# Another latency and a bound on early transposes in the planned order of a pairwise-interaction kernel

### What does this kernel compute?

```python
e = jnp.stack([tbl_0[ids[:, 0]], ..., tbl_31[ids[:, 31]]], axis=1)   # 2048 x 32 x 64
idx_i, idx_j = np.triu_indices(32, k=1)
left = jnp.einsum('bpd,pde->bpe', e[:, idx_i, :], W)                 # W: 496 x 64 x 64
z = jnp.sum(left * e[:, idx_j, :], axis=-1)                          # 2048 x 496
h = jnp.concatenate([z, dense_ctx], axis=1)                          # 2048 x 512
h = jnp.maximum(h @ W_top1 + b_top1, 0.0)                            # 512 x 512
h = jnp.maximum(h @ W_top2 + b_top2, 0.0)                            # 512 x 256
y = h @ W_top3
```

### What does the change do?

The latency that the plan reckons behind TensorE goes from 0.25 to 0.1 us, in each place where it stood. A turn that isn't needed yet may now be put in when VectorE is over 1.5 us behind (before: 1.8), but only while fewer turns have been made than `TURN_BY` allows: a line that rises by 16 over the steps of a block. Turns that a step needs at once are made as before. No instruction's shape changes; their order and the place of waits do.

```diff
-LAG = 0.25
+def TURN_BY(t, i):
+    return PAIRS * (t + (i + 8) / STEPS[t]) + 2
...
     def take(wide):
         nonlocal act, side
-        act = max(act, pe + LAG) + 0.2 + wide / 1200
+        act = max(act, pe + 0.1) + 0.2 + wide / 1200
         side = act + 0.1
...
-                elif may_turn() and side <= pe and behind > 1.8:
+                elif may_turn() and side <= pe and behind > 1.5 and len(turned) < TURN_BY(t, i):
                     turn(where)
...
-            start, k = max(dve, pe + 0.86 + LAG), CSTART[t] + far
+            start, k = max(dve, pe + 0.96), CSTART[t] + far
...
-                sum_dve(where, CSLOTS, pe + LAG)
-                dve = max(dve, pe + LAG) + (2 * WIDE[t] + 66) / 960
+                sum_dve(where, CSLOTS, pe + 0.1)
+                dve = max(dve, pe + 0.1) + (2 * WIDE[t] + 66) / 960
```

More of the change, by code:

```diff
@@ L351, in schedule @@
                 pe += 0.858
-                sum_dve(where, CSLOTS, pe + LAG)
+                sum_dve(where, CSLOTS, pe + 0.1)
                 if mirror >= MSLOTS:
                     dve = max(dve, folded[(mirror - MSLOTS) // 2] + 0.1)
-                dve = max(dve, pe + LAG) + 1.137
+                dve = max(dve, pe + 0.1) + 1.137
                 if mirror % 2:
@@ L363, in schedule @@
                 sum_act(where, 1, CSLOTS - 1)
-                sum_dve(where, CSLOTS - 1, pe + LAG)
+                sum_dve(where, CSLOTS - 1, pe + 0.1)
                 k = CSTART[t] + far
```

### What does the profiler show before the change?

One profiled execution on the slowest core, in us unless ns is written; L12 is line 12 of the kernel. 1 busy time (PEld: TensorE's weight loads), 2 busy tenths in 40 slices (PEclk: granted clock), 3 DMA queues, 4 the chain that ended last, 5 costly groups with the idle time before them and its releaser, 6 DMA issues. The chain is left out here.

```text
span 799.3 us, 16168 instructions
## 1 busy us (share of the span) xinstructions
PE 760.0 (95%) x4468; PEld 324.2 (41%) x4468; DVE 651.5 (82%) x769; ACT 605.3 (76%) x4620; POOL 573.1 (72%) x628
## 2 busy tenths in 40 slices
PE   2788899999999999999999999999999999999998
PEld 1455444444433333333334444443434433334333
DVE  1477788989986788899898888888887999999960
ACT  1456387898867786888899888889885787978942
POOL 6777777777777777777777777777777728778830
PEclk9999999999999999999999999999999999999999
DMA  4771221111122121111222121111123100100010
GB/s 133 210 255 28 54 47 28 47 28 28 48 54 54 28 53 28 28 28 28 56 54 54 27 55 27 27 28 27 27 55 80 28 11 1 27 2 1 2 29 1
DMA packets 27435, 36.45 MB, mean 46 GB/s; under 512 B 10608, under 2 KB 13856, under 8 KB 27344
## 3 DMA queue, kind: packets, MB, share of 16 engines
q0 software_dynamic: 16384, 16.81, 10.0%
q1 hardware_dynamic: 10672, 18.50, 7.9%
q10 hardware_dynamic: 288, 0.10, 0.0%
HBM read 26.97 MB, written 0.01 MB: 34 GB/s over the span
## 5 line engine op out<-in xcount | busy, mean ns | idle before, releaser
L911 ACT ACTIVATE cprods<-cprods 128x64 f32<-128x64 f32 x2236 | 535.3, 244 | 12.5 <-DVE cprods L1008 12.1
L911 ACT ACTIVATION_READ_ACCUMULATOR cprods<-cprods 128x1 f32 x2236 | 424.4, 190 | 0.0
L646 POOL DMA_INDIRECT raw<-in_tbl,idx x352 | 332.9, 946 | 108.3 <-issue 105.5
L999 DVE TENSOR_TENSOR prods<-left,x 128x1024 f32<-128x1024 f32 (+2 forms) x328 | 313.7, 983 | 62.9 <-PE left L732 50.6
L731 PE MATMUL left<-x,w 64*128 64x512 f32 (+2 forms) x656 | 274.7, 524 | 7.7 <-DVE cprods L1008 6.4
L1008 DVE TENSOR_TENSOR cprods<-left,kept 128x1024 f32<-128x1024 f32 x192 | 233.6, 1220 | 50.8 <-PE left L746 45.5
L732 PE MATMUL left<-x,w 64*128 64x512 f32 (+2 forms) x656 | 275.0, 524 | 0.0
L745 PE MATMUL left<-w,x 64*128 64x512 f32 x384 | 205.1, 619 | 2.7 <-DVE cprods L1008 1.4
L746 PE MATMUL left<-w,x 64*128 64x512 f32 x384 | 205.4, 620 | 0.0
L646 POOL DMA_INDIRECT kept<-in_tbl,idx x160 | 151.5, 947 | 51.8 <-issue 48.5
L731 PEld LDWEIGHTS left<-x,w 64*128 64x128 f32 x656 | 110.1, 191 | 139.3 <-issue 77.9
(11 more groups left out here) (47 smaller groups left out, 398.9 us busy)
## 6 DMA issues: line engine op xcount, KB each, us to landing
mixed<-x SPq DMA_DIRECT2D x48, 128.0 KB
raw<-in_tbl,idx POOLq DMA_INDIRECT x352
w<-in_w_pairs SPq DMA_DIRECT2D x5, 768.0 KB, 5.6
kept<-in_tbl,idx POOLq DMA_INDIRECT x160, 2.4
mixed<-x SPq DMA_DIRECT2D x16, 96.0 KB
w<-in_w_pairs SPq DMA_DIRECT2D x2, 640.0 KB, 4.0
w<-in_w_top SPq DMA_DIRECT2D x1, 1024.0 KB
w<-in_w_pairs SPq DMA_DIRECT2D x2, 448.0 KB, 3.2
```

What stands on the lines that cost most here:

```text
L646: pool.indirect_dma_start(rows, None, tables[2 * n + h], bass.IndirectOffsetOnAxis(ap=idx[:, i:i + 1], axis=0),).then_inc(landed, 16)
L911: last = nc.scalar.activation(one, one, ACT.Copy, accum_out=cz[:, c:c + 1])
L999: nc.vector.tensor_tensor(prods_both(q, wide), left_both(u, wide), by, ALU.mult).then_inc(prods_ready, 1)
```

### How fast was the old version?

| | before |
|---|---|
| median of 3 runs | 799.58 us (799.55 to 801.06) |
| profiled execution | 801.06 us, span 799.3 us |
| TensorE matmul busy | 760.0 us, 95% |
| VectorE busy | 651.5 us, 82% |
| ScalarE busy | 605.3 us, 76% |
| GpSimd busy | 573.1 us, 72% |
| mean granted TensorE clock | 0.995 |

### What happened to the run time?

Change in run time: +0.55%.

The kernel with the change takes 804.98 us (median of 5 runs, 804.64 to 805.58) against 801.06 us for the kernel before on the same chip (799.55 to 801.59): ratio 1.0055, 95% interval 1.0044 to 1.0066. It is slower by some 4 us. The profiled execution took 805.22 us, its span 803.4 us; the span before was 799.3 us.

What follows compares the result with a forecast made beforehand. The prediction took TensorE to set the pace, sharing the limit with VectorE from 650 to 750 us. Its terms, 3 - 1 + 0.5, made about +2 us, so 801.8 us, with a range of 797.0 to 807.5.

Steps and rivals of the forecast that it cites:

- Only waits and gaps can change, no work: Whole kernel: no matmul, multiply or copy added or removed, so only waits and gaps at changes of kind can change.
- The bound delays turns, which hold up the gathers, and TensorE waits 3 us more for raw rows: Gather chain: raw slots freed later by bounded transposes add a third to 9.3 us of raw-row waits, about 3 us.
- The example of the first block: First block, step 40: the new bound allows only 16 x 48/88 + 2, so 10 of 16 transposes.
- The lower threshold gives back about 1 us: Threshold 1.5 for 1.8 lets other transposes go earlier and gives back perhaps 1 us.
- The latency of 0.25 fits the trace better; 0.1 costs 0.5 us: Jobs following a copy may wait 0.15 us; some ten places make 1 us, half of it hidden.
- The sum of +2 us: Whole kernel: 3 - 1 + 0.5, about +2 us, slower.
- the term of 3 us: TensorE's added waits for raw rows because the bound on transposes frees the raw slots later: about 3 us.
- The other side: Evenly spread transposes starve VectorE less before bursts: 797 us; chance of faster by over 0.2% given as 0.28.

### Why was the prediction right in direction and short by half?

**The main cause.** The changed kernel is slower by 0.55% because the bound on early turns, planned together with the latency of 0.1 us, takes away what the latency alone wins in blocks 2 and 3. The bound holds only for turns that stand alone, so the plan puts them right ahead of bursts of sums instead. The latency of 0.1 alone left the time where it was (800.63 us against 800.1, ratio 1.0003), with blocks 2 and 3 in 368.5 us where they had taken 372.9; forbidding turns to stand alone in these two blocks, and nothing else, made them 374.5 us and the kernel 804.43 (ratio 1.0048). With the whole change they took 374.1 us, and the kernel has 1.0055. TensorE is then away from VectorE's work for 2.44 us at one such place, and VectorE waited 56.2 us between 228 and 596 us where it waited 50.5 with the latency alone. The last block starts 3.2 us later than before, of 4.1 us in all; in the last block itself GpSimd's late folds cost no more than about 1 us (with one of six adds left out of each fold the ratio was 1.0044). The lower threshold has no part in it: with the bound, both thresholds give the same order of instructions.

**How far this is shown.** That turns at bursts cost 6 us against the latency alone is shown by that run. That they are the whole difference to the kernel before isn't. The kernel before took 372.9 us for blocks 2 and 3, only 1.2 less than with the whole change, and its VectorE waited 53.6 us between 228 and 596 us. The other 2.0 us of the 3.2 lie in blocks 0 and 1, where kernels of one and the same order differ by 1.7. And without any bound, with the threshold of 1.5, when only 4 turns in each of blocks 2 and 3 stand at bursts, these blocks also took 374.1 us and the kernel 802.83 (ratio 1.0041, 1.0025 to 1.0056, against 1.0044 to 1.0066 with the bound). So taking the bound out of the change does not clearly bring the time back, and bunching is one way to lose what the latency alone wins, not the only one.

**Point by point.**

- *Only waits and gaps can change, no work.* Right: both traces have 16168 instructions, and most of the time lost lies in waits between TensorE and VectorE.
- *The bound delays turns, which hold up the gathers, and TensorE waits 3 us more for raw rows.* The bound was the larger part of the cost, but this mechanism is wrong, and it is the step that failed. GpSimd's waits for transposes did grow, from 2.5 to 4.5 us, and its last gather started 1.85 us later. But TensorE's waits for raw rows fell from 9.3 to 5.8 us. They go with the latency: 5.6 to 6.8 us in all kernels planned with 0.1, with or without the bound, and 8.1 to 10.4 in those with 0.25. The example of the first block doesn't hold either: in that block the order is the same with the bound and without it (14 turns by step 40, where the prediction had the bound allow 10), and only 2.9 of the 9.3 us of waits stood there. The prediction read the bound as a rule on all optional turns and missed the branch that adds a turn to a burst without asking for the bound.
- *The lower threshold gives back about 1 us.* Wrong. With the bound it changes no place in the order. Without the bound it costs: 802.83 us against 800.63 for the latency alone.
- *The latency of 0.25 fits the trace better; 0.1 costs 0.5 us.* The reading stands: VectorE started 0.27 us after TensorE was free before the change, 0.29 after it. By itself the cost is nil: a ratio of 1.0003, 0.0009 either way. In its trace blocks 0 and 1 got longer by 2.1 us (close to what equal orders differ by), blocks 2 and 3 shorter by 4.4, and the last block longer by 1.8, 1.5 of which TensorE waited for the last fold. So a gain up to the last block was lost at its end.
- *The sum of +2 us.* Measured +3.9 us (804.98 - 801.06), so the sum was short by half, and 804.98 us lies within the range of 797.0 to 807.5. That the direction came out right is in good part luck: the term of 3 us that gave the sum its sign stands for waits that fell.
- *The other side: evenly spread turns no longer bunch, 797 us.* The opposite happened: in block 3, 17 turns stand ahead of bursts and none alone, where it was 8 and 10. Here the prediction had named what mattered, the waits of VectorE before bursts, with the sign turned round.

**A rival that was right for another kernel.** The bound also delays the mirror steps, and GpSimd then folds back to back to the end, where TensorE needs the last fold for its second transpose. With the bound and the latency of 0.25 this cost all of 10 us: TensorE waited 5.3 us for the last fold, the granted clock went to the lower level for 6.8 us, and the kernel took 810.0 us; with one add left out of each fold it took 800.5. In the changed kernel the last fold ends as late (772.79 us, there 773.07), but TensorE, by the 3 us lost earlier and a burst that now stands ahead of the transpose, waits only 0.4 us for it, and the clock stays up. Shorter folds took it from a ratio of 1.0055 to 1.0044 only.

**What stays open.** With latency 0.25 the bound bunches turns just as much (13 and 17 ahead of bursts in blocks 2 and 3), yet the last block starts at 598.4 us, as before. So bunching costs time together with the plan's 0.1 and not by itself. Why is not shown. Longer rows of steps between fillers (11 rows of five or more in block 3 with 0.1, 5 with 0.25) would fit, but this wasn't tried. Nor was it tried what makes blocks 2 and 3 so short with the latency alone, or why the threshold of 1.5 without a bound undoes it.

### What carries over to other kernels?

A limit on one way of placing a job doesn't limit the job: look for the other branches that place it, and print the order that the plan makes before reasoning about what it ought to make. A filler on the engine that feeds another is best kept shorter than the backlog of that other engine; two fillers side by side are one long one (here 2.44 us, and a wait of 1.70). And a chain on a slow engine that ends just in time (here 16 folds of 5.9 us) turns a harmless delay of its start into a wait at the end of the kernel.

### What was not expected of the hardware?

A wait of 5.3 us on TensorE near the end came with a fall of the granted clock for 6.8 us (770.0 to 776.8 us, 2.1 us into the wait). In another kernel a wait of 2.4 us at the same place, with one of 0.5 us shortly before it, came with a fall for some 7 us (771.5 to 778.4, 1.3 us into the wait). Waits of 0.4, 1.4 and 1.5 us at the same place in three others did not. After the wait of 5.3 us, the transposes, two steps and one burst took 5.13 us (773.21 to 778.34) where the kernel before took 3.47 (767.31 to 770.78), so the lower clock added 1.7 us to the wait. The Trainium skill (TensorE: Matmul & The Clock Gate, "What's actually happening") says that the clock gate follows how busy TensorE has been of late and has two states, 1.2 and 2.4 GHz. These traces agree: TensorE was busy for 2.88 of the 5 us before 770 us, and both falls are to half of the full clock (0.50 granted). Those two waits near the end thus cost more than their length.

The plan's forecast for the latency alone had TensorE end 4.1 us earlier, for the whole change 3.8 us, and the chip showed no difference and a loss of 4 us. So a gain of half a per cent on such a plan is no sign of one on the chip.
